# Attention's last quad ahead of the gathered tokens, and the second batch's routing one step earlier, in a fused attention and expert layer

## The diff under test

- In quad 7, the last weighted tile goes ahead of all gathered tokens on TensorE; ScalarE takes the four squares of quad 7 before it copies the tokens.
- The first weights of expert 0 are loaded beside quads 3, 4 and 5 instead of 5 and 6. ScalarE splits `w2` blocks 0 and 1 and `w1` pair 1 inside quad 7. VectorE's part of `w1` pair 0 moves from the start of quad 7 to behind it.
- The stores of `x1` of quads 6 and 7 are issued once the gathers have landed.
- The normalised rows of quads 6 and 7 are made by ScalarE (`last_rows_act`) instead of GpSimd.
- Each piece of batch 1's choice moves one step of expert 0 forward; the first one's matmul stands before the second hidden block. Batch 1's slots, gathers and token transposes also move one step forward.

```diff
...
                 between(q, 1)
                 weigh_pe(pe, q, 2)
                 between(q, 2)
-                if q == NQ - 1:
-                    tokens_pe(pe, 0, 0)
                 weigh_pe(pe, q, Q - 1)
                 between(q, 3)
                 for i in range(Q):
...
                         score(pe, q + 2, i)
                     if i == 0:
                         between(q, 5)
-            for c in range(1, NC):
+            for c in range(NC):
                 tokens_pe(pe, 0, c)
 
         def attention_act(act):
...
                 if q == CHOOSE_FROM:
                     choice_act(act, 0)
                 if q == NQ - 1:
+                    for f in range(2):
+                        w2_high_act(act, 0, 0, f)
                     for i in range(Q):
                         square_x1(q - 1, i)
+                    w1_high_act(act, 0, 0, 1)
                 if LEAD <= q + 1 < NQ:
                     for i in range(Q):
                         square(q + 1, i)
...
                     for i in range(Q):
                         x_out(q + 2, i)
 
-            for c in range(2):
+            for i in range(Q):
+                square_x1(NQ - 1, i)
+            for c in range(NC):
                 first_tokens_act(act, c)
-                square_x1(NQ - 1, c)
-            for c in range(2, NC):
-                first_tokens_act(act, c)
-            for i in range(2, Q):
-                square_x1(NQ - 1, i)
+
+        def last_rows_act(act, q, tiles):
+
+            for i in tiles:
+                if i == 0:
+                    act.wait_ge(shifted2, q - (NQ - 2) + 1)
+                    act.wait_ge(xn_out[q % 2], 16 * (q // 2))
+                act.activation(xn2[:, q % 2, i, :], x1[:, q % 2, i, :], ACT.Identity,
+                               scale=norm2[:, q % 2, 2, i:i + 1], bias=norm2[:, q % 2, 3, i:i + 1])\
+                   .then_inc(last_rows, 1)
 
         def attention_pool(pool):
             own = Tally(pool_own)
...
                 pool.wait_ge(pool_own, own.n)
                 pool.tensor_tensor(nm[:, s, 2, :], nm[:, s, 0, :], powers[:, :], ALU.pow).then_inc(deviated2, 1)
                 pool.wait_ge(deviated2, q + 1)
-                own.mark(pool.tensor_tensor(nm[:, s, 3, :], nm[:, s, 1, :] if q < LATE else x1mean[:, s, :],
-                                            nm[:, s, 2, :], ALU.mult))
-                pool.wait_ge(pool_own, own.n)
+                shift = pool.tensor_tensor(nm[:, s, 3, :], nm[:, s, 1, :] if q < LATE else x1mean[:, s, :],
+                                           nm[:, s, 2, :], ALU.mult)
+                if q < NQ - 2:
+                    own.mark(shift)
+                    pool.wait_ge(pool_own, own.n)
+                else:
+                    shift.then_inc(shifted2, 1)
 
             def mask_biases(q):
 
...
             for c in range(NC):
                 gather_pool(pool, 0, 0, c)
             deviations(NQ - 2)
+            w2_low_sub(pool, 0, 0, 0)
             deviations(NQ - 1)
-            for f in range(2):
-                w2_low_sub(pool, 0, 0, f)
+            w2_low_sub(pool, 0, 0, 1)
             w1_low_part(pool, 0, 0, 1)
-            for q in (NQ - 2, NQ - 1):
-                for i in range(Q):
-                    rows(q, i)
             promote_pool(pool, 0, 0)
 
         def attention_dve(dve, own, between):
...
                 between(q, 0)
                 if q + 1 < NQ:
                     router_in(q + 1)
-                else:
-                    w1_low_part(dve, 0, 0, 0)
                 if q == NQ - 2:
                     values_dve(dve, own, 0)
                 between(q, 1)
...
                     mean_out(q)
                 between(q, 4)
                 between(q, 5)
-            for c in range(NC - 1):
+            w1_low_part(dve, 0, 0, 0)
+            split_tokens_dve(dve, 0, 0)
+            logits_out(NQ - 2)
+            for c in range(1, NC):
                 split_tokens_dve(dve, 0, c)
-            logits_out(NQ - 2)
-            split_tokens_dve(dve, 0, NC - 1)
             logits_out(NQ - 1)
 
         def attention_over(eng):
...
 
 
         LAST_SLOT = 1
-        HOT_1, SLOTS_1, GATHER_1, TURN_1 = 11, 12, 12, (14, 14, 15, 15)
+        HOT_1, SLOTS_1, GATHER_1, TURN_1 = 10, 11, 11, (13, 13, 14, 14)
         HOT_2, SLOTS_2, GATHER_2 = {1: 0, 3: 1}, {2: 0, 4: 1}, {3: 0, 5: 1}
         OPERANDS_2 = {7: 0, 9: 1, 11: 2, 13: 3}
 
         def choice_piece(b, f):
-            return f if b == 0 and f < N_PIECES else None
+
+            return f + 1 if b == 0 and f + 1 < N_PIECES else None
 
         def next_pair(b, f):
 
...
         def plain_pe(pe):
             for b in range(B):
                 for f in range(KF):
+                    if b == 0 and f == 0:
+                        choice_pe(pe, 1, 0)
                     if f + 1 < KF:
                         hidden_pe(pe, b, f + 1)
                     if b == 0:
...
         def plain_dve(dve, own):
             for b in range(B):
                 for f in range(KF):
-                    if f > 0 and choice_piece(b, f) is not None:
+                    if choice_piece(b, f) is not None:
                         choice_dve(dve, own, 1, choice_piece(b, f))
                         if choice_piece(b, f) == STEPS:
                             values_dve(dve, own, 1)
...
                 sp.wait_ge(added, Q * q + Q)
                 if q + 3 < NQ:
                     sp.dma_start(x_s[:, q % 3, :, :], x_q[q + 3]).then_inc(x_in[q % 3], 16)
-                elif q + 3 == NQ:
+                if q == 3:
                     load_w1(sp, 0, 0, 0)
-                elif q + 3 == NQ + 1:
+                elif q == 4:
                     for f in range(2):
                         load_w2(sp, 0, 0, f)
+                elif q == 5:
                     load_w1(sp, 0, 0, 1)
+                if q == NQ - 2:
+
+                    break
                 sp.dma_start(out_q[q], x1[:, q % 2, :, :]).then_inc(x1_out[q % 2], 16)
                 if q < NQ - 2:
                     sp.wait_ge(normed2, Q * q + Q)
                     sp.dma_start(xn_q[q // QB][q % QB], xn2[:, q % 2, :, :]).then_inc(xn_out[q % 2], 16)
-            load_w1(sp, 0, 0, 2)
+            for c in range(NC):
+                sp.wait_ge(gathered[0][c], 16)
             for f in (2, 3):
                 load_w2(sp, 0, 0, f)
             for q in (NQ - 2, NQ - 1):
-                sp.wait_ge(normed2, Q * q + Q)
+                sp.wait_ge(added, Q * q + Q)
+                sp.dma_start(out_q[q], x1[:, q % 2, :, :]).then_inc(x1_out[q % 2], 16)
+            load_w1(sp, 0, 0, 2)
+            for q in (NQ - 2, NQ - 1):
+                sp.wait_ge(last_rows, Q * (q - (NQ - 2)) + Q)
                 sp.dma_start(xn_q[q // QB][q % QB], xn2[:, q % 2, :, :]).then_inc(xn_out[q % 2], 16)
             plain_sp(sp)
             expert_sp(sp, 1, False)
...
             act.activation(gates[:, :], gates_raw[:, :], ACT.Tanh).then_inc(gates_done, 1)
             attention_act(act)
 
-            for f in range(2):
-                w2_high_act(act, 0, 0, f)
-            w1_high_act(act, 0, 0, 1)
-
+            last_rows_act(act, NQ - 2, range(2))
             choice_act(act, 1)
-
             act.activation(spare_gate[:, :], gates[:, 0:1], ACT.Gelu)
+            last_rows_act(act, NQ - 2, range(2, Q))
 
             act.wait_ge(added, Q * NQ)
             gelu_act(act, 0, 0)
+            last_rows_act(act, NQ - 1, range(Q))
             plain_act(act)
             expert_act(act, 1, False)
             for e in range(2, E - 1):
```

More of the change, by code:

```diff
@@ L262, in flamingo_layer @@
         normed2 = sem("normed2")
+        shifted2 = sem("shifted2")
+        last_rows = sem("last_rows")
         turned = sem("turned")
```

## The program it belongs to

```python
def layernorm(x): return (x - mean(x)) / sqrt(var(x) + 1e-5)

# x: (2, 2048, 512); context: (2, 77, 512); 8 experts, 512 x 2048 x 512, all float32
x = x + tanh(g_xattn[0]) * cross_attention(layernorm(x), context, mask)    # one head of 512
xn = layernorm(x)
probs = softmax(xn @ gate_w.T)                                 # (2, 2048, 8)
g, m = top_k(probs.transpose(0, 2, 1), 512)                    # each expert takes 512 tokens of each batch
h = gelu(xn[m] @ w1)                                           # 512 x 2048
out = x + tanh(g_ffn[0]) * scatter_add(m, g * (h @ w2))
```

## The kernel as it stood

| | before |
|---|---|
| median of 3 runs (lowest to highest) | 1541.45 us (1541.22 to 1543.11) |
| profiled execution: its own time, its span | 1543.0 us, 1541.3 us |
| TensorE matmuls busy | 1494.1 us, 97% |
| VectorE busy | 995.8 us, 65% |
| ScalarE busy | 720.6 us, 47% |
| GpSimd busy | 583.0 us, 38% |
| chain that ended last, share on TensorE | 86% |
| mean granted clock of TensorE, share of full | 0.988 |

### Its profile

One profiled execution on the slowest core, in us unless ns is written; L12 is line 12 of the kernel. 1 busy time (PEld: TensorE's weight loads), 2 busy tenths in 40 slices (PEclk: granted clock), 3 DMA queues, 4 the chain that ended last, 5 costly groups with the idle time before them and its releaser, 6 DMA issues.

```text
span 1541.3 us, 20302 instructions
## 1 busy us (share of the span) xinstructions
PE 1494.1 (97%) x7329; PEld 1227.0 (80%) x7329; DVE 995.8 (65%) x1727; ACT 720.6 (47%) x1270; POOL 583.0 (38%) x552
## 2 busy tenths in 40 slices
PE   7987799999999999999999999999999999999997
PEld 7765577888888888888888888888888888888886
DVE  3688676557766667576657675666667565766543
ACT  2244343455445454454455544445445444554532
POOL 2364555525443144404443244413541444323311
PEclk9999799999999999999999999999999999999999
DMA  7374633533333424243324432333324433342133
GB/s 233 101 238 155 204 96 116 139 119 92 110 93 79 116 70 128 56 106 94 109 83 87 105 110 83 82 104 88 111 67 99 107 97 95 82 110 82 42 76 76
DMA packets 101387, 163.38 MB, mean 106 GB/s; under 512 B 7412, under 2 KB 45316, under 8 KB 101286
## 3 DMA queue, kind: packets, MB, share of 16 engines
q1 hardware_dynamic: 86672, 128.16, 26.5%
q0 software_dynamic: 14400, 33.56, 11.4%
q10 hardware_dynamic: 213, 0.34, 0.1%
HBM read 128.48 MB, written 33.55 MB: 105 GB/s over the span
## 4 chain that ended last, share of the span: by engine, by line
PE 86%; DVE 3%; issue 2%; DMA 1%; ACT 1%; POOL 0%; POOLq 0%; DVEq 0%; ACTq 0%
PE bank L1447 44%; PE bank L1333 35%; PE bank L1309 4%; PE bank L1626 2%; DVE atleast L1018 0%; PE bank L1496 0%; DMA xg<-xn_rows,next_row 0%; DVE count L966 0%; DMA xg<-xn_rows,slot_source 0%; DMA layer_out<-y,slot_row 0%; DVE x L869 0%; DVE hid_low L1325 0%; ACT spare L664 0%; PE bank L1469 0%; POOL w2hl L1294 0%
## 5 line engine op out<-in xcount | busy, mean ns | idle before, releaser
L1447 PE MATMUL bank<-w2hl,hh 128*128 128x512 f32 x2024 | 630.2, 393 | 4.5 <-DVE hid_low L1325 4.5
L1333 PE MATMUL bank<-xo,whl 128*128 128x512 f32 x2352 | 541.5, 389 | 0.1
L1333 PEld LDWEIGHTS bank<-xo,whl 128*128 128x128 f32 x2352 | 441.2, 188 | 92.4 <-issue 0.5
L1447 PEld LDWEIGHTS bank<-w2hl,hh 128*128 128x128 f32 x2024 | 376.8, 188 | 80.1 <-DVE hid_low L1325 4.9
L1447 PE MATMUL bank<-w2hl,hid_low 128*128 128x512 f32 x1012 | 394.9, 390 | 0.0
L1447 PEld LDWEIGHTS bank<-w2hl,hid_low 128*128 128x128 f32 x1012 | 190.5, 188 | 39.9
L1573 POOL DMA_INDIRECT layer_out<-y,slot_row x64 | 104.5, 1632 | 295.5 <-ACT y L1486 280.1
L1263 POOL TENSOR_TENSOR whl<-raw,whl 128x512 fp32r<-128x512 f32 x56 | 81.3, 1453 | 258.1 <-ACT whl L1226 258.1
L1294 DVE TENSOR_TENSOR w2hl<-raw,w2hl 128x512 fp32r<-128x512 f32 x213 | 148.5, 719 | 38.4 <-ACT w2hl L1289 38.4
L1289 ACT ACTIVATE w2hl<-raw 128x512 fp32r<-128x512 f32 x228 | 136.5, 624 | 60.1 <-DMA raw<-in_L_ffn_w 42.1
L1268 POOL TENSOR_TENSOR whl<-wsum,whl 128x512 fp32r<-128x512 f32 x56 | 73.0, 1303 | 183.4 <-ACT whl L1247 183.4
(11 more groups left out here) (239 smaller groups left out, 1759.1 us busy)
## 6 DMA issues: line engine op xcount, KB each, us to landing
raw<-in_L_ffn_w SPq DMA_DIRECT2D x228, 256.0 KB
raw<-in_L_ffn_w SPq DMA_DIRECT2D x72, 512.0 KB
x_s<-in_x SPq DMA_DIRECT2D x8, 1024.0 KB, 9.9
layer_out<-x SPq DMA_DIRECT2D x8, 1024.0 KB, 11.1
xn_rows<-xn SPq DMA_DIRECT2D x8, 1024.0 KB, 5.2
raw_k<-in_L_xattn_Wk SPq DMA_DIRECT2D x1, 1024.0 KB, 6.5
raw_q<-in_L_xattn_Wq SPq DMA_DIRECT2D x1, 1024.0 KB, 8.7
raw_v<-in_L_xattn_Wv SPq DMA_DIRECT2D x1, 1024.0 KB, 11.3
```

The lines of the kernel that those rows point to most:

```text
L1333: last = pe.matmul(bk[:, :], whl[:, p % 2, part, 2 * w + k, :], xo[:, xpart, x, k, :], start=(not adds and k == 0 and part == HIGH and xpa ...
L1447: last = pe.matmul(Y_BANKS[c][:, :], high if hpart == HIGH else low[:, c * P:(c + 1) * P], w2hl[:, f % 4, part, :], start=(s == 0 and hpar ...
```

## A guess before measuring

No engine but a chain from the last x1 tile to batch 1's first count was taken as the bound; 4.0 - 2.7 = 1.3 us net plus 1.1 us gave 2.4 us, so 1539.0 us, range 1535.5 to 1542.8.

## On the chip

The kernel needs nearly the same time, 0.4% less.

The changed kernel takes 1536.36 us (median of 7 runs, 1534.63 to 1538.79) against 1541.98 us for the kernel before on the same chips (7 runs, 1541.22 to 1546.41): 5.6 us less, a ratio of 0.996 with a 95% interval of 0.9948 to 0.9971.

The account below looks back on a forecast made before the run.

Parts of the forecast that it names:

- What bounds the stage: Between the last quads and the plain expert: no engine full, a chain through x1 to batch 1's first count, TensorE idle 4.5 us.
- the earlier weight loads "fall into idle time": Around quad 7: the earlier weight loads, like the row scaling on ScalarE, were to fall into idle time.
- the order of quad 7 shortens the chain: In quad 7: weight split off its head, last tile no longer behind the tokens; x1 complete about 4.5 us sooner.
- The count's gain of 4 us: First count of batch 1's choice on VectorE, ended at 177.6: to end about 4 us sooner.
- half a microsecond: Behind the last x1 tile on ScalarE: given back from the gain because token copies now queue behind the squares.
- The rows on ScalarE: Row scaling of the last quads on ScalarE: claimed to fall into idle time.
- The second hidden block behind the count, 2.72 us: On TensorE: this block moves behind the wait for the first count and costs 2.72 us at the full clock.
- To count nothing for the clock: TensorE's wait ahead of the second hidden block: the clock falls there as before, so no time was counted for it.
- the wait for batch 1's tokens: End of batch 0: choice and gather one step sooner should take away the 1.1 us TensorE waits there.
- the forecast's two terms: Choice one step forward: second hidden block behind the wait costs 2.7 us, earlier gather takes away a 1.1 us wait.

## Looking back

### Why the prediction was right in its range and wrong in its cause

**The main cause.** The gain comes from the transfers, with the splits that follow them. The first weights of expert 0 are loaded beside quads 3 to 5 instead of partly in the same microsecond as batch 0's gathers, are split that much sooner, and the last two `x1` stores wait for the gathers. The gathers then land in 3.5 us instead of 8.2. The kernel before with these transfers alone (loads, their splits, stores) took 1534.67 us against 1542.39 us; the changed kernel without them took 1542.88 us, though by its trace, counted from quad 6's third tile, batch 1's slot matmuls still came 1.9 us sooner than before (7.7 us sooner in the changed kernel). The stores are not needed for it: with only the stores put back, the changed kernel took 1536.56 us, against 1536.36 us. That leaves the loads and the splits that they allow, which no run told apart; loads alone in the kernel of before were not tried either. By the traces of the kernel before and of the same with the new transfers alone, the first count of batch 1's choice ends 6.7 us sooner; a good 4 us of that arise up to the last `x1` tile, where TensorE had waited for gathered tokens, and the rest behind it, where the token splits and GpSimd's weight splits both come sooner.

**What bounds the stage: right.** The forecast named the chain through the last `x1` tile, its squares, the deviation, the scores and the first count of batch 1's choice, with TensorE idle for 4.5 us behind it. That wait is now 2.6 us, behind one hidden block instead of two. From the next slot matmuls of expert 0 on, both kernels take the same time to the end within 0.1 us (1254.3 and 1254.2 us), so everything lies in this stage and the steps just behind it.

**The step that failed: the earlier weight loads "fall into idle time", and the order of quad 7 shortens the chain.** The forecast gave the sooner `x1` to the order, with the last tile no longer behind the tokens. The tokens had been late because the gathers shared the transfer engines with 1 MB of weights, issued from 151.16 us on, and a 1 MB store behind them, while the first gather was issued at 151.37 us. The timeline of the kernel before has the two issues, and TensorE's wait for the gathered tokens ahead of the last weighted tile:

```profile
...
151.16 0.82 SPq L1206 DMA_DIRECT2D raw<-in_L_ffn_w  x2
...
151.37 1.13 POOL L1562 DMA_INDIRECT xg<-xn_rows,next_row  x1 [8.68 <-DVE next_row L1529]
...
159.02 0.66 PE L1582 MATMUL bank<-ident,xg 128*128 128x128 f32 x4 [2.24 <-DMA xg<-xn_rows,next_row]
...
```

With the old order put back into the changed kernel, `x1` was complete 8.1 us after quad 6's third tile (7.9 with the new order, 12.4 before) and the time was 1535.90 us. The new order is worth nothing measurable once the tokens are there in time. With late tokens it does bring `x1` to 9.3 us, but the scores stand behind the token splits on VectorE, so the count ended at 26.0 us (28.4 before, 21.1 in the changed kernel); with the second hidden block behind that count the first output block started at 31.4 us (29.3 before), and the time was that of before. The Trainium skill, "DMA: Bandwidth & Descriptors", section "Issuing engines are not separate DMA queues", says that transfers started from different engines end up on the same 16 DMA engines and interleave; the gathers' 8.2 us beside loads and a store, against 3.5 us without, agree.

**The count's gain of 4 us: too small.** It ended 7.9 us sooner (177.61 to 169.67 us). `x1` gave 5.1 us (4.5 forecast, 0.6 from an earlier start of the stage). That the 4.5 us came out is luck: they were credited to the order, and the transfers made them. From `x1` to the last scores the changed kernel takes 1.0 us longer (half a microsecond was forecast, for token copies; here two of the three operations that make the last scores took 1.20 us each beside GpSimd's split), and from there to the count 5.2 us instead of 9.0. This last term was missed: in the kernel before GpSimd splits weights and makes rows all through that stretch, and VectorE operations beside it take several times as long (the key's shift 1.20 us against 0.23). The Trainium skill, "SBUF — State Buffer", section "Who interferes with whom", says that a VectorE instruction with two SBUF inputs contends with a GpSimd instruction that reads SBUF, that one in a two-port mode contends with GpSimd, and that on trn2 a reduction never does; the trace agrees, with the count's reduction at 1.78 us beside GpSimd and 1.75 us without.

**The rows on ScalarE: forecast to fall into idle time, worth 2.7 us.** Ahead of the choice they do cost nothing on ScalarE: the exponential behind the first two rows still waited 3.65 us for VectorE. What the forecast left out is that VectorE runs faster without them on GpSimd. With the rows back on GpSimd the changed kernel took 1539.09 us, 2.7 us more. In the kernel before with the new transfers alone, GpSimd made them with less harm (count at 21.7 us after quad 6's third tile, 23.4 in the changed kernel with the rows back): there it began them 2.5 us later, at 167.22 us against 164.72, behind the key's shift.

**The second hidden block behind the count, 2.72 us: right in sign, and larger.** With the choice put a step later again the first output block started 3.9 us sooner. The block took 4.58 us behind the wait, in a stretch with a granted clock of 0.83 (170 to 180 us), so partly at the lower of TensorE's levels, 1.2 GHz. To count nothing for the clock was right to within a microsecond, as the kernel before paid the same kind of price on its first output block (178.54 to 184.06 us, 5.5 us where the changed kernel needs 2.9). Of the 3.9 us, 2.4 come back later through the earlier choice and gather, 1.1 to 1.2 of them the wait for batch 1's tokens, which the forecast had. The net cost of this step is 1.5 us by the traces and 1.7 us by the medians, whose intervals overlap, so the medians alone would not settle it; the forecast's two terms gave 1.6 us.

**The sum.** 2.4 us were forecast and 5.6 us measured, inside the range by 0.9 us. Late gathers through weight loads (4.5 us at `x1`, credited to the order) and VectorE slowed by GpSimd (3.8 us ahead of the count, left out) are both larger than the net of 2.4 us. That the time fell into the range owes to this in part, and not to the mechanism that the forecast named.

### What to carry to other kernels

Before crediting an order with a gain, look at what makes the awaited data late: here moving 1 MB of loads, with the splits behind them and two stores, away from four gathers did all that a new order was to do. A load that nobody waits for still costs, if it runs beside a transfer that somebody does wait for. And on a chain of small VectorE operations compare the same operation with and without GpSimd at work; if they differ, GpSimd's work belongs before or behind the chain.

### What the runs showed of the hardware that was not expected

- Small VectorE operations can take the pace of GpSimd's beside them. The three that make a quad's scores, on 32 columns, took 0.18 to 0.19 us alone and 1.20 us, for two of them, while GpSimd split a weight block at about 1.25 us each; in the changed kernel with the loads and stores of before all three took 1.2 to 1.3 us.
- Four gathers of 256 KB landed in 3.5 us with nothing issued beside them, in 4.6 us with a 1 MB store issued just ahead (a second followed 6 us later), and in 7.9 to 8.2 us with 1 MB of weights and a 1 MB store issued beside them. Whether the kind or the amount of the traffic makes the difference was not tried.
